# Router of a graph-attention and expert kernel: rank sums in bf16, logits read one slot later, gates made in the next stage

## The edit

The rank sums take bf16 operands: the triangle of ones, the ones, the choices (`given`) and the running counts (`seen`). The first row of each expert's region, which was the start value of row 0 of the counts, is now an operand of its own (`base`), with one more matmul. VectorE reads the logits in slot 1 and makes its five choosing steps in slots 3 to 7. ScalarE takes the router's exponential at the end of slot 2, ahead of two copies of slot 3. VectorE no longer makes the gates graph by graph: it keeps the two best probabilities and the sum of each row, and makes all gates in four instructions at the end of its work in the experts' stage. Four constants move from whole-kernel memory to that of the first stage.

```diff
-    m.before = sb("before_me", [P, P])
-    m.ones = sb("all_ones", [P, P])
+    m.before = sb("before_me", [P, P], BF16)
+    m.ones = sb("all_ones", [P, P], BF16)
+    m.base = sb("first_row_of_expert", [P, EXPERTS], BF16)
...
-    m.seen = sb("seen_before", [P, 2, EXPERTS])
+    m.seen = sb("seen_before", [P, 2, EXPERTS], BF16)
+    m.top = sb("top_probs_of_all", [P, GRAPHS * TILES, TOP])
+    m.total = sb("prob_sum", [P, GRAPHS * TILES])
...
-        given = sb("given_to", [P, TILES, EXPERTS])
+        given = sb("given_to", [P, TILES, EXPERTS], BF16)
...
-        CHOICE_AT = ((2, 0), (3, 0), (4, 0), (5, 0), (6, 0))
+        CHOICE_AT = ((3, 0), (4, 0), (5, 0), (6, 0), (7, 0))
...
+                        if s == 2 and route:
+                            act.wait_ge(lg_read, b - 1)
+                            act.activation(prob[:, :, :], prob[:, :, :], ACT.Exp).then_inc(prob_exp, 1)
                         if s == 3 and tail:
                             values_copy(b - 1, 1)
                         if s == 3 and scores:
                             max_high(b, 1)
-                        if s == 3 and route:
-                            act.wait_ge(lg_read, b - 1)
-                            act.activation(prob[:, :, :], prob[:, :, :], ACT.Exp).then_inc(prob_exp, 1)
...
                     if k == 0:
                         dve.wait_ge(prob_exp, c + 1)
-                        dve.tensor_reduce(psum_all[:, :], prob[:, :, :], AX.X, ALU.add)
+                        dve.tensor_reduce(m.total[:, bass.ds(c * TILES, TILES)], prob[:, :, :], AX.X, ALU.add)
...
                     if k == 1:
-                        dve.tensor_tensor(tsum[:, 0, :], top[:, :, 0], top[:, :, 1], ALU.add)
+                        dve.tensor_copy(m.top[:, bass.ds(c * TILES, TILES), :], top[:, :, 0:TOP])
...
                     if k == 2:
-                        dve.scalar_tensor_tensor(tsum[:, 1, :], psum_all[:, :], 1e-9, tsum[:, 0, :],
-                                                 ALU.mult, ALU.add)
...
                     if k == 3:
-                        dve.reciprocal(tsum[:, 0, :], tsum[:, 1, :])
...
                     if k == 4:
-                        dve.tensor_tensor(m.gates[:, bass.ds(c * TILES, TILES), :], top[:, :, 0:TOP],
-                                          tsum[:, 0, :].unsqueeze(2).to_broadcast([P, TILES, TOP]),
-                                          ALU.mult)
...
-                            if route and s == 0:
+                            if route and s == 1:
                                 shift_logits(b - 2, half)
...
                             pe.matmul(RANKS, m.ones[:, :],
                                       m.seen[:, u, :].unsqueeze(1).to_broadcast([P, TILES, EXPERTS]),
+                                      start=False, stop=False)
+                            pe.matmul(RANKS, m.ones[:, :],
+                                      m.base[:, :].unsqueeze(1).to_broadcast([P, TILES, EXPERTS]),
                                       start=False, stop=True).then_inc(rank_psum, 1)
...
+                def gates_of_all():
+                    chain = Chain(dve, gate_steps, 0)
+                    chain.link(dve.tensor_reduce(tsum[:, 0, :], m.top[:, :, :], AX.X, ALU.add))
+                    chain.link(dve.scalar_tensor_tensor(tsum[:, 1, :], m.total[:, :], 1e-9, tsum[:, 0, :],
+                                                        ALU.mult, ALU.add))
+                    chain.link(dve.reciprocal(tsum[:, 0, :], tsum[:, 1, :]))
+                    dve.tensor_tensor(m.gates[:, :, :], m.top[:, :, :],
+                                      tsum[:, 0, :].unsqueeze(2).to_broadcast([P, GRAPHS * TILES, TOP]),
+                                      ALU.mult)
+
                 split_weights(0, 0, 0)
                 split_rows(0, 0)
                 staggered(step)(dve)
+                gates_of_all()
```

More of the change, by code:

```diff
@@ L130, in place @@
     m.ident = sb("ident", [P, P])
-    m.wq, m.wk, m.wv, m.wo = (sb(n, [P, HID]) for n in ("wqT", "wkT", "wvT", "woT"))
-    m.bo = sb("bo_rows", [P, HID])
+    m.wo = sb("woT", [P, HID])
     m.router = sb("routerT", [P, EXPERTS])
-    m.before = sb("before_me", [P, P])
-    m.ones = sb("all_ones", [P, P])
+    m.before = sb("before_me", [P, P], BF16)
+    m.ones = sb("all_ones", [P, P], BF16)
+    m.base = sb("first_row_of_expert", [P, EXPERTS], BF16)
     m.small = sb("small_constants", [P, 2 * EXPERTS + TILES])
@@ L173, in sem @@
             return ctx.enter_context(nc.semaphore(name))
+        m.wq, m.wk, m.wv, m.bo = (sb(n, [P, HID]) for n in ("wqT", "wkT", "wvT", "bo_rows"))
         stats = sb("ln_stats", [P, 2, TILES, 6])
@@ L258, in _ @@
                 pool.memset(m.seen[:, :, :], 0.0).then_inc(half_ready, 1)
+                pool.memset(m.base[:, :], 0.0).then_inc(half_ready, 1)
                 pool.memset(minus_half[:, :], -0.5).then_inc(half_ready, 1)
-                pool.wait_ge(half_ready, 3)
+                pool.wait_ge(half_ready, 4)
                 pool.sem_inc(m.ones_ready, 1)
@@ L465, in tensor @@
         pe.matmul(self.m.psum[:, 2, 0:EXPERTS], self.m.ones[:, :], self.m.seen[:, GRAPHS % 2, :],
-                  start=True, stop=True).then_inc(self.cnt_psum, 1)
+                  start=True, stop=False)
+        pe.matmul(self.m.psum[:, 2, 0:EXPERTS], self.m.ones[:, :], self.m.base[:, :],
+                  start=False, stop=True).then_inc(self.cnt_psum, 1)
     def vector(self, dve):
@@ L562, in stage_attention @@
         prob = sb("router_probs", [P, TILES, EXPERTS])
-        psum_all = sb("prob_sum", [P, TILES])
         top = sb("top_probs", [P, TILES, 8])
         topi = sb("top_experts", [P, TILES, 8], mybir.dt.uint32)
-        tsum = sb("top_sum", [P, 2, TILES])
         hot = sb("choice_one_hot", [P, TILES, TOP, EXPERTS])
-        given = sb("given_to", [P, TILES, EXPERTS])
+        given = sb("given_to", [P, TILES, EXPERTS], BF16)
         added = sb("given_in_graph", [P, EXPERTS])
@@ L931, in pick_rows @@
                         dve.tensor_copy(pos2[:, cu, :, :], posf[:, :, :]).then_inc(pos_ready, 1)
-                dve.tensor_copy(m.seen[0:1, 0, :], m.small[0:1, EXPERTS:2 * EXPERTS])
+                dve.tensor_copy(m.base[0:1, :], m.small[0:1, EXPERTS:2 * EXPERTS])
                 def body(b, n, u, scores, maxima, tail, route, rows):
@@ L1159, in stage_experts @@
             "weights_high", "rows_high", "rows_split"))
-        off_ready, dest_ready = sem("offset_ready"), sem("dest_ready")
+        off_ready, dest_ready, gate_steps = sem("offset_ready"), sem("dest_ready"), sem("gate_steps")
+        tsum = sb("top_sum", [P, 2, GRAPHS * TILES])
         y_out = [sem(f"block_stored{q}") for q in range(DEEP)]
@@ L1472, in layout @@
         "bo": c(np.broadcast_to(bo, (P, HID))), "router": c(router_w.T),
-        "before": np.triu(np.ones((P, P), np.float32), 1),
+        "before": np.triu(np.ones((P, P), np.float32), 1).astype(mybir.dt.np(BF16)),
         "small": small,
```

## What the kernel has to compute

```python
x = x + gnn(layernorm(x), adj)                      # attention: softmax(q k / 4 + log(adj + 1e-6)) v
flat = layernorm(x)                                 # 16 * 512 rows of 128
probs = softmax(flat @ router_w.T)                  # 8 experts
topk_probs, topk_idx = top_k(probs, 2)
topk_probs = topk_probs / (sum(topk_probs) + 1e-9)  # the gates
out = sum over the two choices of gate * expert(flat)
x = x + out
```

## The kernel as it stood

| what | value |
|---|---|
| time, median of 3 runs | 1108.73 us (1105.06 to 1111.59) |
| profiled execution, its own time | 1106.68 us |
| span of its profile | 1104.6 us |
| TensorE (PE) busy | 926.5 us, 84% |
| VectorE (DVE) busy | 873.9 us, 79% |
| GpSimd (POOL) busy | 736.9 us, 67% |
| ScalarE (ACT) busy | 564.2 us, 51% |
| of 200 to 600 us (attention): PE, DVE, POOL, ACT busy | 382.09, 330.44, 324.18, 266.87 us |

### Its profile

One profiled execution on the slowest core, in us unless ns is written; L12 is line 12 of the kernel. 1 busy time (PEld: TensorE's weight loads), 2 busy tenths in 40 slices (PEclk: granted clock), 3 DMA queues, 4 the chain that ended last, 5 costly groups with the idle time before them and its releaser, 6 DMA issues. The chain is left out here.

```text
span 1104.6 us, 21880 instructions
## 1 busy us (share of the span) xinstructions
PE 926.5 (84%) x5698; PEld 561.6 (51%) x5698; DVE 873.9 (79%) x1963; ACT 564.2 (51%) x1085; POOL 736.9 (67%) x526
## 2 busy tenths in 40 slices
PE   4665598989999999999999999843999999999900
PEld 2433033334444434444444434333999999999900
DVE  7998667788879887888788887444989898989735
ACT  5333165666666666666667667511333333333334
POOL 4777056649888988888888988862555555555534
PEclk9988599999999999999999999856999999999955
DMA  3556323214222332233222420015777777777467
GB/s 118 183 162 183 115 84 96 68 30 116 88 76 77 108 103 84 67 91 112 81 77 75 115 82 12 15 54 172 208 218 221 216 222 219 219 214 220 141 207 256
DMA packets 80837, 143.72 MB, mean 130 GB/s; under 512 B 18208, under 2 KB 50848, under 8 KB 78752
## 3 DMA queue, kind: packets, MB, share of 16 engines
q1 hardware_dynamic: 72096, 125.31, 38.9%
q0 software_dynamic: 8704, 17.97, 4.6%
HBM read 107.02 MB, written 35.93 MB: 129 GB/s over the span
## 5 line engine op out<-in xcount | busy, mean ns | idle before, releaser
L688 POOL TENSOR_TENSOR weights<-weights,adj_T 128x1024 f32<-128x1024 f32 x128 | 317.1, 2498 | 109.7 <-ACT weights L771 108.0
L771 ACT ACTIVATE weights<-psum 128x512 f32<-128x512 f32 x512 | 287.6, 595 | 176.6 <-PE psum L1034 166.5
L943 DVE TENSOR_REDUCE minus_max<-psum 128x2 f32<-128x1024 f32 x256 | 305.7, 1212 | 21.7 <-PE psum L1047 21.0
L1201 POOL DMA_INDIRECT outs_by_choice<-block_out,row_of_result x144 | 158.1, 1098 | 141.2 <-issue 60.6
L1034 PE MATMUL psum<-q_stack,k_stack 98*128 98x512 bf16 x512 | 177.5, 389 | 17.0 <-ACT weights L771 15.2
L1047 PE MATMUL psum<-k_stack,q_stack 96*128 96x512 bf16 x512 | 161.0, 397 | 27.3 <-ACT four_ident L760 13.8
L1306 PE MATMUL psum<-block_T_parts,w_parts 128*128 128x256 f32 x1296 | 176.0, 290 | 2.9 <-DVE block_T_parts L1228 2.9
L1306 PEld LDWEIGHTS psum<-block_T_parts,w_parts 128*128 128x128 f32 x1296 | 161.0, 193 | 11.8 <-DVE block_T_parts L1228 6.5
L697 POOL DMA_INDIRECT rows_by_expert<-xn,row_index x128 | 126.6, 989 | 35.9 <-issue 34.1
L999 PE MATMUL psum<-weights,v_pad 128*32 128x512 f32 x1024 | 138.8, 615 | 1.9 <-POOL weights L688 1.9
L1032 PE MATMUL psum<-log_adj_T,four_ident 128*128 128x512 f32 x384 | 139.7, 475 | 0.5 <-ACT weights L771 0.2
(11 more groups left out here) (139 smaller groups left out, 1183.0 us busy)
## 6 DMA issues: line engine op xcount, KB each, us to landing
w_block<-w SPq DMA_DIRECT2D x72, 384.0 KB, 3.3
adj_T<-adjT SPq DMA_DIRECT2D x16, 1024.0 KB, 5.7
w_block<-w SPq DMA_DIRECT2D x72, 192.0 KB, 2.6
qk_parts_dram<-qk_parts SPq DMA_DIRECT2D x16, 768.0 KB, 4.1
q_stack<-qk_parts_dram SPq DMA_DIRECT2D x192, 64.0 KB, 2.2
k_stack<-qk_parts_dram SPq DMA_DIRECT2D x192, 64.0 KB, 2.2
block_rows<-rows_by_expert SPq DMA_DIRECT2D x72, 130.0 KB
results_of_choices<-outs_by_choice SPq DMA_DIRECT2D x32, 256.0 KB, 3.9
```

The costliest lines, as they stand in the source:

```text
L688: pool.tensor_tensor(ex[:, s % RING, :, :], ex[:, s % RING, :, :], adj[:, u, s % HALF // 2, :].unsqueeze(1).to_broadcast([P, 2, NODES]), A ...
L771: act.activation(ex[:, s % RING, h, :], ST[h], ACT.Exp, scale=DH ** -0.5).then_inc(exp_ready, 1)
L943: dve.tensor_reduce(mx[:, 2 * (1 - u) + g, col:col + 2], SM[s % 2], AX.X, ALU.max, negate=True).then_inc(max_done, 1)
L1201: pool.indirect_dma_start(outs_d[:, :], bass.IndirectOffsetOnAxis(ap=dest[:, q, t:t + 1], axis=0), yr[:, q, t, :], None).then_inc(y_out[q] ...
```

## Timing with the edit

The edit cost 2.6% of the run time.

| | before | changed |
|---|---|---|
| time, median | 1106.89 us (1104.9 to 1111.59, 4 runs) | 1136.62 us (1134.61 to 1139.69, 4 runs) |
| ratio | 1 | 1.0257 (1.0231 to 1.0283) |
| span of the profile | 1104.6 us | 1137.4 us |
| mean length of a window, over 11 windows | 35.80 us | 38.51 us |
| first block of the experts on ScalarE (`block_T`) | 761.7 us | 794.2 us |

The kernel became slower by 2.6%, some 30 us. The length of a window is the distance between two reads of the logits (before (649.17 - 255.37) / 11, after (681.71 - 258.09) / 11). Eleven windows longer by 2.71 us make 29.8 us of the 32.8 us by which the profiled span grew: nearly all of the loss lies in the crowded windows of the attention stage, those with work of several graphs in them.

A forecast was written before the change was run, and what follows sets the result against it. TensorE was taken to set the pace in the attention stage, VectorE second. Gains of 8 + 5 + 1 us (the last from the last two graphs' serial chain), less some 2 us, made 12 us: 1097 us, range 1088 to 1107 us.

The forecast's parts named there:

- First term: Attention stage, TensorE: rank sums of some 1.1 us take 0.5 to 0.6 us in bf16, saving 8 us over 16 windows.
- Second term: Attention stage, VectorE: filling the logits and exponential waits gives TensorE back 0.4 us a window, 5 us over twelve or so.
- the 0.50 us idle: TensorE's wait for VectorE before L1047, one of a few such waits it was to get back.
- VectorE loses the gate product (1197 ns) and the top sum (577 ns): Attention stage: VectorE is rid of these two instructions and gains one small copy.
- The gates at the end of the experts' stage add nothing: End of experts' stage: gates made there fall where VectorE has nothing else to do, adding no time.
- The strongest way to a slower time: Crowded windows: later choosing steps and new copy (1.2 us) delay maxima, 1 us in each of 12; near 1115 us; slower: 0.05.

## Looking back

### Why the prediction was wrong

The prediction gave 1097 us, 12 us faster; the measured change is 30 us slower.

**The main cause.** The addition `given`, which sums the two choices of each row on VectorE, moved from slot 5 to slot 6 with the other choosing steps. There it started while GpSimd ran two products of attention weights with the adjacency, and ended only with the second of them: 4.37 to 4.40 us in 12 of the 16 windows, 3326 ns on average instead of 245. VectorE's next maximum was late, and TensorE idled 2.35 or 2.36 us in each of the nine crowded windows from 300 to 640 us. In six of the nine its granted clock was then 0.50 to 0.54 for about 3 us. Windows grew from 35.80 to 38.51 us. With that one addition made by a reduction, in the same place and with the same bf16 output, it took 212 ns, the clock of the crowded windows came back from 0.97 to 1.00, and the ratio to the kernel before fell from 1.0257 to 1.0063: 21.5 of the 28 us that the ratio stands for (0.0257 of 1107).

The Trainium skill, "SBUF — State Buffer", section "Who interferes with whom", says that a VectorE instruction with two inputs in SBUF contends with a GpSimd instruction that reads SBUF, and that `tensor_reduce` never does on this chip. The traces agree: 4.38 us for the addition beside a reduction of 0.26 us that began just before it under the same products. By that section `tensor_scalar`, with one input, can contend as well in some of its modes; the epsilon addition, held 2828 ns once the two additions were gone, is in line with that, though no run shows its mode.

**First term: the rank sums in bf16 save 0.5 us a window, 8 us.** The shortening was right and larger: the next operation starts 0.15 us after the first rank sum instead of 1.03 us. Its worth was not a fixed number. With `given` held, going back to fp32 cost 13 us (1.0373 less 1.0257). With `given` and the addition for the running counts both made by reductions it cost nothing (1.0076 either way). In the kernel before, the bf16 sums alone made it slower by 1.65%: the second norm's shift on VectorE then started earlier beside GpSimd's adjacency addition and stood behind it, 934 ns instead of 298, with ScalarE and TensorE waiting behind it. That chain is read from the trace and was not tested by a run of its own.

**Second term: reading the logits later and the exponential earlier fill VectorE's two waits, and TensorE gets back what it waited for.** The waits did go: over the attention stage VectorE's 46.3 us before the logits became 12.5, and its 25.5 us before the sum of probabilities became 2.0. TensorE got nothing back. From 330 to 630 us its matmuls had waited 1.3 us for VectorE's maxima, 0.16 us in each of 8 windows, and in the changed kernel they waited 21.7 us. This is the step that failed. The sum took 5 us of gain from the freed time and put the new slots of the choosing steps at nothing, without looking at what GpSimd runs there; there one addition was held for some 4.37 us in a window, which cost 21.5 of the 28 us. The earlier slots alone were no way out: with the last four of the five steps put back in them and all else as changed, the kernel took 1.0398 of the time before, with the addition for the running counts held 3437 ns and the copy of the best probabilities 1457 ns. The size was off as well: the 0.50 us idle that the term started from is that of the weight loads, which overlap the matmuls; the matmul engine itself had been idle for only 0.05 us there (406.68 to 406.73 in the trace of before).

**VectorE loses the gate product (1197 ns) and the top sum (577 ns).** These were read as the price of the work. The unheld instruction takes 0.15 to 0.17 us; the rest was the hold. The trace of before had it: in one window the top sum ends at 404.80 and a product of GpSimd at 404.77, the gate product at 412.50 and a product at 412.48. Read so, these rows would have warned that an addition put into slot 6 can wait for GpSimd's products there.

**The gates at the end of the experts' stage add nothing.** Right: their four instructions run from 1079.47 to 1080.92 us, and VectorE then idles 14.38 us until its next stage. The first block of the experts starts 32.5 us later than before, and the span is 32.8 us longer, so at most 0.3 us was lost behind it.

**The strongest way to a slower time.** The prediction gave it a chance of 0.05 for any slower time: the later steps and a hold of 1.2 us for the new copy, just before maxima that TensorE waits for, ending near 1115 us. A hold ahead of the maxima was right. But it did not say what the hold was on, the copy took only 366 ns on average, and the size was taken from the gate product, which got in after the first of two products; `given` waited for both. The lower clock wasn't in it.

**What stays open.** With `given` replaced the kernel was still 0.6% slower than before. Three more instructions were made by reductions one after another; each became short, others were held in their place, and the ratio stayed between 1.0076 and 1.0082. With all four replaced, TensorE's matmuls still waited 10.0 us for VectorE's maxima from 330 to 630 us, against 1.3 us in the kernel before. No kernel was free of holds, so it isn't shown that they are the whole remainder; that the choosing steps come a slot later is a rival for it that no run excludes.

### What to carry to other kernels

Where VectorE and GpSimd share a schedule, a slot has a price for each kind of VectorE instruction: look up, in the trace, what GpSimd runs at that moment before moving a small element-wise instruction there, and prefer a reduction where the arithmetic allows one. A small instruction whose mean is several times its minimum may be a wait and not work; find what ends when it ends. In a tuned schedule, taking a wait away shifts all that follows, so judge it by where the next instructions land, and by what the granted clock of TensorE is behind the idle times that result.

### What the runs showed of the hardware that was not expected

- The hold can go through two products. In the changed kernel `given` started 0.37 us into the first of two products that follow one another without a gap (4.70 us for both) and ended with the second. In the kernel before, the gate product started 1.55 us into the first of two and ended with the first after 1.20 us, though there too the second followed without a gap. Why the one was let in between and the other not is open.
- The hold goes the other way too. GpSimd's product takes 2.34 to 2.39 us as a rule; in the kernel before, all 26 that took over 2.5 us between 200 and 790 us began while VectorE ran its own product with the adjacency (2.72 us for the one at 409.75, with VectorE's from 409.03 to 410.25).
- After TensorE idled 2.36 us in the changed kernel, and 1.75 us with the bf16 sums alone, the next stretch of 3 us had a granted clock of 0.50. It did not always: in three of nine windows of the changed kernel the clock stayed at 1.00 behind the same idle time. In the kernel before, idle times of at most 1.0 us before the score matmuls left the stretch from 300 to 640 us at 1.00.
- Less work for TensorE, some 0.87 us a window (0.16 us from the first rank sum to the next operation instead of 1.03), made the kernel slower by 1.65% when it was the only change.
